# Tokens on ScalarE's DMA queue, one piece per partition, and a shift row read in PSUM, in an adaLN block with attention and MoE

## The chip, the cores and the metric

The kernel runs on one core of a Trainium2 chip, as one launch. The metric is the device time in microseconds, the median of the runs shown. A profile of one execution stands beside it.

## The reference, cut to what matters

The block has two batches of 512 tokens with 256 features. A conditioning vector per batch gives six modulation vectors, and the first layer norm is scaled and shifted by two of them (`ca`, `sa`) before an attention of additive kind; the second is scaled and shifted by two others before a mixture of 16 experts (6 per token) with a shared expert.

```python
mod = (_silu(L0_c) @ L0_wmod).reshape(L0_c.shape[0], 6, 1, -1)
sa, ca, ga, sb, cb, gb = (mod[:, 0], mod[:, 1], mod[:, 2], mod[:, 3], mod[:, 4], mod[:, 5])
...
h = _layernorm(x, axis=-1) * (1 + ca) + sa
x = x + ga * _L0_attn_ref(h, ...)          # its first step is a layer norm of h, with ln_g and ln_b
h = _layernorm(x, axis=-1) * (1 + cb) + sb
x = x + gb * _L0_ffn_ref(h, ...)
```

## The kernel before

All engine programs are written out by hand, each in its own order, and meet at semaphores; no planner orders anything. What matters here is the head of the kernel, the first ten microseconds or so, and how it leads into the rest.

*Data.* `xtok` holds the tokens, 128 to a tile, four tiles per batch, features along the free axis (`tok(b, t)`). `wmod` holds the 256 x 1536 modulation weights with the contraction on the partitions, as two halves `k`. `ROW_PRODUCTS` lists four products of TensorE, in the order `ca` and `sa` of batch 0, then of batch 1: each multiplies `cs_wide` (silu(c), repeated over 128 columns) with 256 columns of `wmod`, so that the same modulation row comes out on all 128 partitions in a PSUM bank (`row_ps`). The first two use the banks `u_ps[0]` and `u_ps[1]`.

*Loads.* SP's queue issues, in this order: `cT` (the conditioning vector), the `ca` columns of `wmod`, the first two token tiles of batch 0, the `sa` columns, the `ga` columns, all tokens of batch 1, the small vectors `vec`, five projection weights, the rest of `wmod`, three expert tiles, `xT`, the gate weights. ScalarE's queue issues token tiles 2 and 3 of batch 0 as its first instruction, then computes `cs` = silu(c) (L577). In HBM the tokens lie row by row, so a partition's share of two tiles is two pieces of 1 KB; the `wmod` columns are cut out of long rows, two pieces of 1 KB (or 3 KB) per partition.

*TensorE.* `rows(0)` waits for `cs_wide` and `ca_in`, `rows(1)` for `sa_in`; then come the `ga` modulation and `rows(2)`, `rows(3)` (L407, L422). After that the list `HEAD` of transposes and projections runs; each entry uses one of six PSUM banks in turn, and entry `q1`, which takes `u_ps[0]`, waits until all four rows have been copied (`rows_ready`). Entry `qa0` takes `u_ps[1]`.

*ScalarE.* `rows_out(n)` copies row `n` from PSUM into `ca_rows` (adding 1) or `sa_rows` (L663): rows 0 and 1 first, then the five `proj_high` (rounded copies of the projection weights, L589), then rows 2 and 3.

*VectorE.* In order: `cs_wide` (L995); `ln1_stats(0)`, bn_stats of four tiles (L731) and their moments (L737); `center(0)`, (x - mean) times the `ca` row (L761); `ln1(0)`, times 1/std plus the `sa` row (L770), then bn_stats and moments of the result; `ln1_stats(1)`; `normalize(1, 0)` (L783), which releases TensorE's transposes of batch 0; `center(1)`; and so on into the attention.

*GpSimd.* `inverse_std` adds eps (L272) and raises to the power -0.5 (L274), once the moments are ready; for batch 0 it comes first in its queue, twice, then the low parts of the projection weights.

After the attention, expert steps run in a loop bound by TensorE until the end.

Of the kernel before, what the change touches and what calls it, by code (L numbers as in the profile page):

```python
# [27 lines left out]
ALU = mybir.AluOpType  # L28
ACT = mybir.ActivationFunctionType
AX = mybir.AxisListType  # L30

P = 128
# [42 lines left out]
def adaln_block(nc, a):  # L75
    ctx = ExitStack()
    with ctx:
        def sb(name, shape, dt=F32):
            return ctx.enter_context(nc.sbuf_tensor(name, shape, dt))
# [10 lines left out]
        cT = sb("cT", [P, KD, B])  # L90
        cs = sb("cs", [P, KD, B])
        cs_wide = sb("cs_wide", [P, KD, B, P])
        wmod = sb("wmod", [P, KD, 6 * D])
        sa_rows = sb("sa_rows", [P, B, D])
        ca_rows = sb("ca_rows", [P, B, D])
        modT = sb("modT", [P, len(MOD_T), KD, B])
        gate_sign = sb("gate_sign", [P, 2, KD, B])
# [103 lines left out]

            return (name[:-1], int(name[-1])) if name[-1].isdigit() else (name, 0)

        x_tok = a["x"].rearrange("(t p) d -> p t d", p=P)

        block = ctx.enter_context(nc.Block())

# [1 line left out]
        @block.sync  # L209
        def _(sp):  # L210
            sp.dma_start(cT[:], a["cT"]).then_inc(c_in, 16)
            wmod_rows = a["wmod"].rearrange("(k p) n -> p k n", p=P)
            sp.dma_start(wmod[:, :, D:2 * D], wmod_rows[:, :, D:2 * D]).then_inc(ca_in, 16)
            sp.dma_start(xtok[:, 0:NT // 2, :], x_tok[:, 0:NT // 2, :]).then_inc(x_in[0], 16)
            sp.dma_start(wmod[:, :, 0:D], wmod_rows[:, :, 0:D]).then_inc(sa_in, 16)
            sp.dma_start(wmod[:, :, 2 * D:3 * D], wmod_rows[:, :, 2 * D:3 * D]).then_inc(ga_in, 16)
            sp.dma_start(xtok[:, NT:, :], x_tok[:, NT:, :]).then_inc(x_in[2], 16)
            sp.dma_start(vec[:], a["vec"]).then_inc(vec_in, 16)
            for j in range(len(PROJ)):
                sp.dma_start(aw[:, j, :], a["aw"][:, j, :]).then_inc(aw_in[j], 16)  # L220
            sp.dma_start(wmod[:, :, 3 * D:], wmod_rows[:, :, 3 * D:]).then_inc(wmod_in, 16)

            def load_tile(i, n):

                sp.dma_start(stage[:, n, :], a["tiles"][i]).then_inc(tile_in[n], 16)

            def spread_weights(s):

                b, t, n = s // STEPS, s % STEPS - SHARED_STEPS, s % CWIDE
                if t == 0:  # L230
                    sp.wait_ge(crow_out[b], 16)
                if s >= CWIDE:
                    sp.wait_ge(act_ready, s - CWIDE + 1)
                first = t * P // I
                cut = min((first + 1) * I - t * P, P)
                parts = ((0, cut, first), (cut, P, first + 1)) if cut < P else ((0, P // 2, first), (P // 2, P, first))
                for p0, p1, e in parts:
                    sp.dma_start(cwide[p0:p1, n, :],
                                 a["crows"][b, e:e + 1, :].to_broadcast([p1 - p0, S])).then_inc(cwide_in[n], 16)

            for i in range(STAGE):
                load_tile(i, i)
            sp.dma_start(xT[:], a["xT"]).then_inc(xT_in, 16)
            sp.dma_start(wgate[:], a["gateT"]).then_inc(gate_in, 16)
            for i in range(STAGE, STAGE + 1):
                sp.wait_ge(wl_ready, i - STAGE + 1)
                load_tile(i % STEPS, i % STAGE)
            for s in range(2 * STEPS):
                if not shared(s):
                    spread_weights(s)  # L250
                i = s + STAGE + 1
                if i < 2 * STEPS:
                    sp.wait_ge(wl_ready, i - STAGE + 1)
                    load_tile(i % STEPS, i % STAGE)
# [123 lines left out]
        def _(pe):  # L378
# [23 lines left out]
            def rows(n):  # L402

                b, col = ROW_PRODUCTS[n]
                pe.wait_ge(ca_in if col else sa_in, 16)
                for k in range(KD):
                    ins = pe.matmul(row_ps[n][:, 0:D], cs_wide[:, k, b, :], wmod[:, k, col:col + D],  # L407
                                    start=k == 0, stop=k == KD - 1)
                ins.then_inc(rows_done, 1)

# [4 lines left out]
            def modulation(names, landed, out):  # L415

                pe.wait_ge(landed, 16)
                for i, name in enumerate(names):
                    for m in range(KD):
                        o, c = (i * KD + m) * B, (2 + MOD_T[name]) * D + m * P  # L420
                        for k in range(KD):
                            ins = pe.matmul(out[:, o:o + B], wmod[:, k, c:c + P], cs[:, k, :],  # L422
                                            start=k == 0, stop=k == KD - 1)
                ins.then_inc(mod_done, 1)

# [96 lines left out]
            pe.wait_ge(consts_ready, 1)  # L522
            for g in HEAD[:-1]:
                if g == (0, "q1"):
                    pe.wait_ge(rows_ready, len(ROW_PRODUCTS))
                if g == (0, "v0"):

                    pe.wait_ge(inverted, 2)
                group(*g)
                if g == (1, "v1"):  # L530
                    modulation(["sb", "cb", "gb"], wmod_in, y_ps[1])
# [40 lines left out]

        @block.scalar
        def _(act):
            act.dma_start(xtok[:, NT // 2:NT, :], x_tok[:, NT // 2:NT, :]).then_inc(x_in[1], 16)
            act.wait_ge(c_in, 16)
            act.activation(cs[:], cT[:], ACT.Silu).then_inc(cs_ready, 1)  # L577

# [80 lines left out]
            def rows_out(n):  # L659
                b, col = ROW_PRODUCTS[n]  # L660
                act.wait_ge(rows_done, n + 1)
                rows, more = (ca_rows, 1.0) if col else (sa_rows, 0.0)
                act.activation(rows[:, b, :], row_ps[n][:, 0:D], ACT.Copy, bias=more).then_inc(rows_ready, 1)  # L663

            act.preload_act_table(ACT.Exp)
            for n in range(2):
                rows_out(n)
            for name in PROJ:
                proj_high(PROJ[name])
            for n in range(2, 4):  # L670
# [56 lines left out]
        def _(dve):  # L727
# [28 lines left out]
            def center(b):  # L756

                dve.wait_ge(var_ready[0], b + 1)
                dve.wait_ge(rows_ready, 2 * b + 1)
                for t in range(NT):  # L760
                    mark(dve.scalar_tensor_tensor(out=tok(b, t), in0=tok(b, t), scalar=mean(0, b, t),  # L761
                                                  in1=ca_rows[:, b, :], op0=ALU.subtract, op1=ALU.mult))

            def ln1(b):

                dve.wait_ge(rstd_ready[0], b + 1)
                dve.wait_ge(rows_ready, 2 * b + 2)
                settle()
                for t in range(NT):
                    mark(dve.scalar_tensor_tensor(out=tok(b, t), in0=tok(b, t), scalar=inv(0, b, t),  # L770
                                                  in1=sa_rows[:, b, :], op0=ALU.mult, op1=ALU.add))
                first = marked() - NT + 1
                for t in range(NT):
                    settle(first + t)
                    token_stats(b, t)
                moments(1, b)
# [352 lines left out]
```

## Time and profile before

| | |
|---|---|
| median of 3 runs | 309.16 us (309.04 to 312.16) |
| profiled execution | 308.13 us, of which the span of its instructions is 306.3 us |
| TensorE matmul busy | 273.9 us (89%) |
| VectorE busy | 214.7 us (70%) |
| ScalarE busy | 143.6 us (47%) |
| GpSimd busy | 143.8 us (47%) |
| DMA | 37.51 MB, mean 122 GB/s |

The shares are means over the whole span. TensorE's is that of the long expert loop. In the head (the first fortieth of the span is 7.66 us) the page shows TensorE at 3 tenths, VectorE at 3 tenths and the DMA engines at 7 tenths; in the second fortieth VectorE is at 9 tenths. Durations in the prediction come from the one profiled execution.

### The profile page before, as it was taken

The numbers are of one execution on the slowest core, as the hardware profiler recorded it, in microseconds if no ns is written. First come the engines' busy times: TensorE is split into PE (matmuls) and PEld (weight loads), VectorE is DVE, ScalarE is ACT, GpSimd is POOL, SyncE is SP. The second block draws the span as 40 slices with busy tenths as digits, with TensorE's granted clock in tenths as the row PEclk, the third lists the DMA queues.
The fourth block names the chain that finished last, engine by engine and source line by source line (L and its number), as shares of the span: only waits on it lengthen the run. The fifth ranks groups of instructions, "written<-read, shape, count | busy, mean of one in ns | idle before, by whom it ended". The sixth has DMA issues, their size and how long they took to land.

```text
span 306.3 us, 3707 instructions
## 1 busy us (share of the span) xinstructions
PE 273.9 (89%) x1156; PEld 215.3 (70%) x1156; DVE 214.7 (70%) x349; ACT 143.6 (47%) x221; POOL 143.8 (47%) x99
## 2 busy tenths in 40 slices
PE   3469454998889899999999999999999999999995
PEld 2337342786667667788888788788888888888883
DVE  3997998997488999799946866744545445545444
ACT  4524722353553436883454457654444454444430
POOL 1584387788144355475436244434444334444200
PEclk9956956695999999999999999999999999999998
DMA  7940002101014835356544433347455544453201
GB/s 237 396 174 1 0 0 65 40 0 51 4 51 109 240 121 171 89 152 189 163 153 126 162 100 123 105 142 211 154 167 171 169 154 136 148 164 120 68 2 68
DMA packets 18352, 37.51 MB, mean 122 GB/s; under 512 B 2944, under 2 KB 4736, under 8 KB 18208
## 3 DMA queue, kind: packets, MB, share of 16 engines
q1 hardware_dynamic: 17424, 35.95, 37.4%
q10 hardware_dynamic: 912, 1.38, 1.3%
q8 instruction: 7, 0.11, 0.2%
q14 instruction: 9, 0.07, 0.1%
HBM read 36.20 MB, written 1.11 MB: 122 GB/s over the span
## 4 chain that ended last, share of the span: by engine, by line
PE 66%; DVE 21%; issue 4%; DMA 3%; ACT 2%; POOL 2%; SPq 0%; DVEq 0%; ACTq 0%
PE bank L385 21%; PE bank L394 21%; PE bank L386 21%; DVE xtok L783 3%; DVE stats L731 2%; DVE mxl L748 1%; DVE xtok L770 1%; DMA cwide<-crows 1%; DMA xtok<-in_x 1%; PE bank L480 1%; DVE run L857 1%; DVE run L814 1%; DVE act_l L981 1%; POOL rstd L274 1%; DVE xtok L761 1%
## 5 line engine op out<-in xcount | busy, mean ns | idle before, releaser
L279 POOL TENSOR_TENSOR wl<-stage,wh 128x768 fp32r<-128x768 f32 x50 | 96.1, 1923 | 115.7 <-ACT wh L585 115.7
L385 PE MATMUL bank<-hh,wh 128*128 128x512 f32 x200 | 80.3, 401 | 3.1 <-DVE act_l L981 1.7
L386 PE MATMUL bank<-hh,wl 128*128 128x512 f32 x200 | 79.2, 396 | 0.0
L657 ACT ACTIVATE act_h<-bank 128x512 fp32r<-128x512 f32 x50 | 29.9, 598 | 83.1 <-DVE bank L974 83.0
L394 PE MATMUL bank<-hl,wh 128*128 128x512 f32 x200 | 62.9, 396 | 0.0
L969 DVE TENSOR_TENSOR bank<-bank,cwide 128x512 f32<-128x512 f32 x44 | 30.7, 697 | 39.8 <-PE bank L394 38.5
L981 DVE TENSOR_TENSOR act_l<-bank,act_h 128x512 fp32r<-128x512 f32 x50 | 34.2, 683 | 22.1 <-ACT act_h L657 22.0
L385 PEld LDWEIGHTS bank<-hh,wh 128*128 128x128 f32 x200 | 37.6, 188 | 14.3 <-DVE act_l L981 4.2
L394 PEld LDWEIGHTS bank<-hl,wh 128*128 128x128 f32 x200 | 37.5, 188 | 9.0
L386 PEld LDWEIGHTS bank<-hh,wl 128*128 128x128 f32 x200 | 37.6, 188 | 8.3
L585 ACT ACTIVATE wh<-stage 128x768 fp32r<-128x768 f32 x50 | 41.8, 840 | 0.0
L651 ACT ACTIVATE sg<-bank 128x512 f32<-128x512 f32 x50 | 29.9, 597 | 24.9 <-PE bank L394 24.6
L974 DVE TENSOR_TENSOR bank<-sg,bank 128x512 f32<-128x512 f32 x50 | 34.8, 696 | 9.1 <-DVEq L971 3.6
L385 PE MATMUL bank<-act_h,wh 128*128 128x512 f32 x100 | 39.4, 394 | 0.0
L386 PE MATMUL bank<-act_h,wl 128*128 128x512 f32 x100 | 39.4, 394 | 0.0
L394 PE MATMUL bank<-act_l,wh 128*128 128x512 f32 x100 | 39.0, 390 | 0.0
L385 PEld LDWEIGHTS bank<-act_h,wh 128*128 128x128 f32 x100 | 18.8, 188 | 4.5
L394 PEld LDWEIGHTS bank<-act_l,wh 128*128 128x128 f32 x100 | 18.8, 188 | 4.5 <-DVE act_l L981 0.2
L386 PEld LDWEIGHTS bank<-act_h,wl 128*128 128x128 f32 x100 | 18.8, 188 | 4.3
L783 DVE TENSOR_SCALAR xtok<-xtok,mv,rstd 128x256 f32<-128x256 f32 x16 | 11.8, 799 | 3.8 <-POOL rstd L274 3.8
L814 DVE RECIPROCAL run<-run 128x256 f32<-128x256 f32 x8 | 13.9, 1741 | 0.0
L385 PE MATMUL bank<-h2h,awh 128*128 128x512 f32 x12 | 7.4, 614 | 7.0 <-DVE run L860 6.6
(118 smaller groups left out, 319.7 us busy)
## 6 DMA issues: line engine op xcount, KB each, us to landing
stage<-in_tiles SPq DMA_DIRECT2D x50, 384.0 KB, 3.4
cwide<-crows SPq DMA_DIRECT2D x40, 128.0 KB, 3.4
cwide<-crows SPq DMA_DIRECT2D x8, 224.0 KB, 3.4
cwide<-crows SPq DMA_DIRECT2D x8, 192.0 KB, 3.4
qkv<-in_aw SPq DMA_DIRECT2D x5, 256.0 KB, 5.7
cwide<-crows SPq DMA_DIRECT2D x8, 160.0 KB, 3.5
xT<-in_xT SPq DMA_DIRECT2D x1, 1024.0 KB, 10.9
outT<-xT ACTq DMA_DIRECT2D x4, 256.0 KB, 3.4
```

Source lines behind the costliest of these rows:

```text
L279: pool.tensor_tensor(wl[:, r % RING, :], stage[:, r % STAGE, 0:WCOLS], wh[:, r % RING, 0:WCOLS], ALU.subtract).then_inc(wl_ready, 1)
L385: pe.matmul(out, wts_h[k], x_h[k], start=first and k == 0, stop=False)
L386: pe.matmul(out, wts_l[k], x_h[k], start=False, stop=False)
L394: ins = pe.matmul(out, wts_h[k], x_l[k], start=False, stop=last and k == n - 1)
L585: act.activation(wh[:, r % RING, :], stage[:, r % STAGE, :], ACT.Copy).then_inc(wh_ready, 1)
L651: act.activation(sg[:, r % 2, :], g_ps[r % 2][:], ACT.Silu).then_inc(silu_done, 1)
L657: act.activation(act_h[:, r % 3, :], u_ps[r % 2][:], ACT.Copy).then_inc(acth_ready, 1)
L783: dve.tensor_scalar(tok(b, t), tok(b, t), mean(ln, b, t), inv(ln, b, t), ALU.subtract, ALU.mult).then_inc(done, 1)
L814: last[m] = mark(dve.reciprocal(run[:, m, c], run[:, m, c]))
L969: dve.tensor_tensor(u, u, cwide[:, r % CWIDE, :], ALU.mult).then_inc(weighted, 1)
L974: dve.tensor_tensor(u, sg[:, r % 2, :], u, ALU.mult).then_inc(act_ready, 1)
L981: dve.tensor_tensor(act_l[:, r % 3, :], u_ps[r % 2][:], act_h[:, r % 3, :], ALU.subtract).then_inc(actl_ready, 1)
```

## The change

Both halves of batch 0's tokens are issued on ScalarE's queue, the first half first, ahead of the Silu; SP's queue loses that transfer, and the rest of it moves up by one place. The tokens are laid out on the host as [partition, tile, feature], and `wmod` as [partition, modulation vector, half, column], so that what one transfer brings to a partition is one piece. The shift row `sa` of batch 0 is no longer copied by ScalarE: `ln1(0)` reads it in PSUM, after `rows_done` (TensorE's own count) and not after `rows_ready`; `sa_rows` shrinks to one row, that of batch 1, and the counts of `rows_ready` are adapted.

```diff
-        wmod = sb("wmod", [P, KD, 6 * D])
-        sa_rows = sb("sa_rows", [P, B, D])
+        wmod = sb("wmod", [P, 6, KD, D])
+        sa_rows = sb("sa_rows", [P, D])
...
-        x_tok = a["x"].rearrange("(t p) d -> p t d", p=P)
+        x_tok = a["x"]
...
             sp.dma_start(cT[:], a["cT"]).then_inc(c_in, 16)
-            wmod_rows = a["wmod"].rearrange("(k p) n -> p k n", p=P)
-            sp.dma_start(wmod[:, :, D:2 * D], wmod_rows[:, :, D:2 * D]).then_inc(ca_in, 16)
-            sp.dma_start(xtok[:, 0:NT // 2, :], x_tok[:, 0:NT // 2, :]).then_inc(x_in[0], 16)
-            sp.dma_start(wmod[:, :, 0:D], wmod_rows[:, :, 0:D]).then_inc(sa_in, 16)
-            sp.dma_start(wmod[:, :, 2 * D:3 * D], wmod_rows[:, :, 2 * D:3 * D]).then_inc(ga_in, 16)
+            sp.dma_start(wmod[:, 1], a["wmod"][:, 1]).then_inc(ca_in, 16)
+            sp.dma_start(wmod[:, 0], a["wmod"][:, 0]).then_inc(sa_in, 16)
+            sp.dma_start(wmod[:, 2], a["wmod"][:, 2]).then_inc(ga_in, 16)
             sp.dma_start(xtok[:, NT:, :], x_tok[:, NT:, :]).then_inc(x_in[2], 16)
...
-                    ins = pe.matmul(row_ps[n][:, 0:D], cs_wide[:, k, b, :], wmod[:, k, col:col + D],
+                    ins = pe.matmul(row_ps[n][:, 0:D], cs_wide[:, k, b, :], wmod[:, col // D, k, :],
...
                 if g == (0, "q1"):
-                    pe.wait_ge(rows_ready, len(ROW_PRODUCTS))
+                    pe.wait_ge(rows_ready, len(ROW_PRODUCTS) - 1)
...
-            act.dma_start(xtok[:, NT // 2:NT, :], x_tok[:, NT // 2:NT, :]).then_inc(x_in[1], 16)
+            for n in range(2):
+                t = slice(n * NT // 2, (n + 1) * NT // 2)
+                act.dma_start(xtok[:, t, :], x_tok[:, t, :]).then_inc(x_in[n], 16)
             act.wait_ge(c_in, 16)
...
-            for n in range(2):
-                rows_out(n)
+            rows_out(0)
             for name in PROJ:
                 proj_high(PROJ[name])
...
             def ln1(b):
 
                 dve.wait_ge(rstd_ready[0], b + 1)
-                dve.wait_ge(rows_ready, 2 * b + 2)
+                dve.wait_ge(rows_ready, 3) if b else dve.wait_ge(rows_done, 2)
+                sa = sa_rows[:] if b else row_ps[1][:, 0:D]
                 settle()
                 for t in range(NT):
                     mark(dve.scalar_tensor_tensor(out=tok(b, t), in0=tok(b, t), scalar=inv(0, b, t),
-                                                  in1=sa_rows[:, b, :], op0=ALU.mult, op1=ALU.add))
+                                                  in1=sa, op0=ALU.mult, op1=ALU.add))
...
-        "x": tokens,
+        "x": np.ascontiguousarray(tokens.reshape(B * NT, P, D).transpose(1, 0, 2)),
...
-        "wmod": np.ascontiguousarray(x["L0_wmod"]),
+        "wmod": np.ascontiguousarray(x["L0_wmod"].reshape(KD, P, 6, D).transpose(1, 2, 0, 3)),
```

## Rows read from the trace of the kernel before

**Rows 1.** The page's chain that ended last: shares of the span by engine.

```profile
PE 66%; DVE 21%; issue 4%; DMA 3%; ACT 2%; POOL 2%; SPq 0%; DVEq 0%; ACTq 0%
```

**Rows 2.** Chain of waits in order of time, first 11 us: start us, us, what.

```profile
1.65 3.75 DMA xtok<-in_x
...
7.33 0.53 POOL var_eps L272
...
7.94 1.14 POOL rstd L274
...
9.10 1.67 DVE xtok L770 x4
```

**Rows 3.** Timeline, first 9 us: start us, us, engine, line, operation [idle before, releaser].

```profile
0.73 0.47 ACTq L575 DMA_DIRECT2D xtok<-in_x  x1
...
1.18 0.42 SPq L213 DMA_DIRECT2D wmod<-in_wmod  x1
1.23 1.28 ACT L577 ACT_TABLE_LOAD   x1 [1.23 <-PEq L1121]
...
3.19 0.20 ACT L577 ACTIVATE cs<-cT 128x4 f32<-128x4 f32 x1 [0.68 <-DMA cT<-in_cT]
...
3.43 0.43 DVE L995 COPY cs_wide<-cs 128x512 f32<-128x512 f32 x1 [3.43 <-ACT cs L577]
...
4.69 3.49 PE L407 MATMUL bank<-wmod,cs_wide 128*128 128x256 f32 x8 [4.69 <-DMA wmod<-in_wmod]
5.43 1.41 DVE L731 BATCH_NORM_STATS2 stats<-xtok 128x6 f32<-128x256 f32 x4 [1.57 <-DMA xtok<-in_x]
...
6.77 0.38 ACT L663 ACTIVATE ca_rows<-bank 128x256 f32<-128x256 f32 x1 [2.07 <-PE bank L407]
6.87 0.38 DVE L737 BATCH_NORM_AGGREGATE mv<-stats 128x2 f32<-128x6 f32 x4
...
7.28 1.67 DVE L761 SCALAR_TENSOR_TENSOR xtok<-xtok,mv,ca_rows 128x256 f32<-128x256 f32 x4
...
8.22 0.38 ACT L663 ACTIVATE sa_rows<-bank 128x256 f32<-128x256 f32 x1 [1.07 <-PE bank L407]
```

**Rows 4.** Windows of the head: stretch, busy us by engine, PEclk, DMA share, GB/s.

```profile
0.00:2.00 2.00, 0.00 (x0) 0.00 (x0) 0.00 (x0) 0.77 (x1) 0.80 (x9) 1.00 0.06 10
2.00:3.00 1.00, 0.00 (x0) 0.00 (x0) 0.00 (x0) 0.51 (x1) 0.00 (x0) 1.00 0.88 280
3.00:4.00 1.00, 0.00 (x0) 0.00 (x0) 0.43 (x1) 0.79 (x2) 0.00 (x0) 1.00 0.87 284
4.00:5.00 1.00, 0.31 (x1) 0.34 (x2) 0.00 (x0) 0.70 (x1) 0.00 (x0) 1.00 1.00 295
5.00:6.00 1.00, 1.00 (x3) 0.82 (x3) 0.57 (x2) 0.00 (x0) 0.00 (x0) 1.00 1.03 358
...
10.00:12.00 2.00, 0.80 (x4) 0.37 (x2) 2.00 (x6) 1.84 (x4) 0.00 (x0) 1.00 1.06 401
```

**Rows 5.** Transfers: us from issue to landing; first line wmod's four.

```profile
DMA to landing us min/median/max: 3.4/4.4/7.4
...
xtok<-in_x ACTq DMA_DIRECT2D x1, 256.0 KB, 3.1
...
cT<-in_cT SPq DMA_DIRECT2D x1, 2.0 KB, 2.4
```

**Rows 6.** VectorE multiplies of 128x512, by form: busy, mean ns of one | idle before.

```profile
L974 DVE TENSOR_TENSOR bank<-sg,bank 128x512 f32<-128x512 f32 x50 | 34.8, 696 | 9.1 <-DVEq L971 3.6 <-ACT sg L651 0.6 <-DVE bank L969 0.5
...
L842 DVE TENSOR_TENSOR qkv<-qkv 128x512 f32<-128x512 f32 x2 | 1.4, 675 | 0.0
L832 DVE TENSOR_TENSOR qkv<-qkv 128x512 f32<-128x512 f32 x2 | 1.3, 659 | 0.0
```

**Rows 7.** Windows of two later stretches: columns as in the windows above.

```profile
52.00:58.00 6.00, 5.39 (x13) 4.24 (x14) 4.36 (x3) 1.38 (x2) 3.37 (x3) 0.50 0.27 85
60.00:68.00 8.00, 8.00 (x49) 7.05 (x48) 7.86 (x7) 4.79 (x7) 6.88 (x6) 1.00 0.00 0
```

More of the change, by code:

```diff
@@ L220, in _ @@
                 sp.dma_start(aw[:, j, :], a["aw"][:, j, :]).then_inc(aw_in[j], 16)
-            sp.dma_start(wmod[:, :, 3 * D:], wmod_rows[:, :, 3 * D:]).then_inc(wmod_in, 16)
+            sp.dma_start(wmod[:, 3:], a["wmod"][:, 3:]).then_inc(wmod_in, 16)
             def load_tile(i, n):
@@ L419, in modulation @@
                     for m in range(KD):
-                        o, c = (i * KD + m) * B, (2 + MOD_T[name]) * D + m * P
+                        o, c = (i * KD + m) * B, slice(m * P, (m + 1) * P)
                         for k in range(KD):
-                            ins = pe.matmul(out[:, o:o + B], wmod[:, k, c:c + P], cs[:, k, :],
+                            ins = pe.matmul(out[:, o:o + B], wmod[:, 2 + MOD_T[name], k, c], cs[:, k, :],
                                             start=k == 0, stop=k == KD - 1)
@@ L661, in rows_out @@
                 act.wait_ge(rows_done, n + 1)
-                rows, more = (ca_rows, 1.0) if col else (sa_rows, 0.0)
-                act.activation(rows[:, b, :], row_ps[n][:, 0:D], ACT.Copy, bias=more).then_inc(rows_ready, 1)
+                rows, more = (ca_rows[:, b, :], 1.0) if col else (sa_rows[:], 0.0)
+                act.activation(rows, row_ps[n][:, 0:D], ACT.Copy, bias=more).then_inc(rows_ready, 1)
             act.preload_act_table(ACT.Exp)
-            for n in range(2):
-                rows_out(n)
+            rows_out(0)
             for name in PROJ:
@@ L758, in center @@
                 dve.wait_ge(var_ready[0], b + 1)
-                dve.wait_ge(rows_ready, 2 * b + 1)
+                dve.wait_ge(rows_ready, b + 1)
                 for t in range(NT):
```

## The prediction

> **What bounds the kernel now.** The page's chain, cut by engine, says that two thirds of what sets the end is TensorE work and a fifth VectorE work [rows 1]. The change touches only loads and layer-norm work of the first ten microseconds, so the question is whether that stretch lies on the path, and which of its waits ends last there.
>
> The chain of waits, read in order of time, answers the first part. It starts with the transfer of the first half of batch 0's tokens, issued at 1.65 and landed 3.75 us later; then come the four bn_stats and the moments (timed in [rows 3]), GpSimd's eps and power, and the second layer-norm step, L770, at 9.10 [rows 2]. What follows L770 is VectorE work back to back. So whatever moves 9.10 moves what comes after it, about one to one, as long as no other input is late.
>
> The timeline of that stretch answers the second. VectorE sat idle 1.57 us before its first bn_stats, waiting for tokens [rows 3]. That looks like the prize. But a second chain runs beside it: silu(c) at 3.19, cs_wide at 3.43, then the scale weights (columns D to 2D of wmod, "ca") landing, the row products on TensorE from 4.69, the copy ca_rows from 6.77 to 7.15, and only then the centering L761 at 7.28 [rows 3]. The moments were ready at 6.87 + 0.38 = 7.25. The two chains meet within 0.10 us of each other (7.25 against 7.15). Freeing one of them gains 0.1 us, and then the other one decides. Between the centering's end (7.28 + 1.67 = 8.95) and L770 another 0.15 us is spent waiting for GpSimd's power, which ended at 9.08 [rows 2].
>
> **The change, part by part.**
>
> *Tokens on ScalarE's queue.* The first half is issued at 0.73 in place of 1.65. The transfer that had this place took 3.1 us [rows 5], so tokens 0 and 1 land near 3.83, before VectorE is even done with cs_wide (3.86). The second half is issued at about 1.20, behind the first. ScalarE pays for it: one more issue of 0.47 us goes ahead of the Silu table load, which moves from 1.23 to 1.70 and ends at 2.98 in place of 2.51 [rows 3]. The load of cT lands at 0.73 + 2.4 = 3.13 [rows 3, 5], so silu(c) stays at 3.19; the cover left is 0.15 us, and if it were gone the cost would be what is over it. On SP's queue everything behind the tokens (sa, ga, batch 1's tokens, vec, the five projection weights, the rest of wmod, the tiles) is issued 0.5 us sooner; none of it is on the chain.
>
> *The contention with ca.* This is the term that decides. ca is still issued second on SP, at 1.18, and landed 3.4 us later, at 4.58 (the shortest of the four wmod transfers [rows 5]); TensorE starts at 4.69. Before, only 256 KB of tokens ran beside it. Now 512 KB do. I count bytes from the windows [rows 4]: 20 KB by 2.0 us, 300 by 3.0, 584 by 4.0, 879 by 5.0, 1237 by 6.0. The first token half and ca are 526 KB, a sum reached at 3.80; ca's landing at 4.58 is 0.78 behind it. After the change, the token queue starts 0.45 us (1.18 - 0.73) ahead of ca, some 126 KB at 280 GB/s. If the two queues then share evenly, ca is complete when the tokens have sent 126 + 262 = 388 KB, 650 KB in all. At the rate of before that is reached at 4.22, and ca lands at 5.00, 0.42 later. The larger pieces may raise the rate. In rows, transfers moved 401 GB/s from 10 to 12 us, where pieces of 2 KB and more ran; 280 to 295 from 2 to 5, with pieces of 1 KB; but 358 from 5 to 6, still with pieces of 1 KB [rows 4]. So piece size is not the whole of the slow start. Bounds: at 401 the 630 KB after 2.0 take 1.57 us and ca lands at 4.35 (0.23 sooner); the far end is that all the tokens pass ahead of ca, 788 KB, at 4.69 on the old curve, landing at 5.47 (0.89 later). I take 317, halfway between the rate of before (630 KB in 2.22 us is 284) and some 350 as seen from 5 to 6: 1.99 us, landing at 4.77, **+0.19 us**.
>
> The Trainium skill, "DMA: Bandwidth & Descriptors", section "Why small descriptors are slow (HBM only)", puts the price of a piece at about 3 cycles beside one cycle for each 32 bytes: 35 cycles for 1 KB and 67 for 2 KB, some 4.5% more rate. By it 284 would become 297, ca would land at 4.90, and the sum below would come out 0.13 us higher.
>
> *Behind ca.* Row product, copy and centering follow ca as before: 4.69 to 7.15 is 2.46 us, and the centering starts 0.03 behind the copy. With ca at the old time, the centering would start at 7.18 in place of 7.28 and end at 8.85. The moments are out of the way: with 317 GB/s all tokens (136 KB more, shared with sa, so 272) are sent by 4.85 and landed by about 5.6. The last two bn_stats end 0.7 later, the moments 0.4 later, at 6.7; the power ends 1.83 after them (7.25 to 9.08), at 8.5. So L770 starts behind the centering at 8.88 in place of 9.10: **-0.22 us**, plus what ca is late.
>
> *The shift row in PSUM.* It drops ScalarE's copy (8.22 to 8.60 [rows 3]) out of L770's wait. The copy ended before 9.10 already, so against the old time this is worth nothing; against an L770 at 8.88 or 9.1 it would not be late either. It decides only where L770 would start before 8.60, with ca over 0.28 us sooner and the copy not. TensorE's two products run without a gap from 4.69 to 8.18 [rows 3], so the second product's end (some 8.2 plus ca's shift) is no bound. ScalarE's next work waits for projection weights and gains nothing. In return, four operations read one operand in PSUM. Multiplies of 128x512 cost 696 ns with one such operand and 675 with none [rows 6]: 21 ns each, at half the length some 10. Ends: nothing, and 4 x 37 ns (were each as dear as 696 against the 659 of the cheapest such form [rows 6]; estimate), 0.15. I take **+0.06 us**.
>
> *Layouts alone.* wmod's new index order changes no matmul shape. The larger last part of wmod is first read far behind this stretch, after both batches' value projections, and batch 1's tokens come in pieces of 4 KB, sooner than before; both are worth nothing while the loads before them hold.
>
> **Sum:** +0.19 - 0.22 + 0.06 = +0.03 us. The profiled execution took 308.13 us, so 308.2; the median, 309.16, stands 1.03 above it, so **309.2 us**.
>
> **Rivals.**
>
> *Faster: the large pieces win.* At 401 GB/s, ca lands 0.23 sooner: -0.23 - 0.22 + 0.06 = -0.4, so 308.8. The floor is cs_wide's end at 3.86, 0.83 before TensorE's old start: -1.0 in all, 308.2. For it speak the 401 GB/s; against it, that the first microseconds were slow whatever ran. Even all 1.57 us of idle time and the 0.15 behind it would be 0.6% of the whole.
>
> *Slower: ca gives way to the tokens.* At the old rate, +0.42 - 0.22 + 0.06 = +0.3, 309.4; at the far ends +0.89 - 0.22 + 0.15 = +0.8, 310.0. It decides once ca lands later than 4.74. For it speaks that both queues filled the engines to a share of 0.87 and more from 2 us on [rows 4]. The Trainium skill ("DMA: Bandwidth & Descriptors", "Issuing engines are not separate DMA queues") says the same against the change: transfers of several engines interleave on the same DMA engines, and a second issuer saves only issue time.
>
> *Slower by more: TensorE's clock turns late.* The granted clock is 0.50 from 52 to 58 us and 1.00 from 60 to 68, with TensorE 8.00 us busy there [rows 7]; so full a TensorE sets the pace of that stretch, where projections of both batches run. If a small shift of the head let the clock rise 4 us later, those 4 us would do half the work: +2 us, 311.2; with the whole stretch slow, 317. The same luck could take 2 us out of it. For it: the level does change between two stretches in which TensorE had much the same to do. Against: the head moves by tenths, and the work that precedes each turn moves with it. Its point of decision is the clock between 58 and 60.
>
> *The change does nothing at all* would be the ca chain at the very same times: L770 at 8.88, 309.0, inside the forecast.
>
> **How the numbers follow.** Forecast (L770 within 0.25 us of 9.10): 0.55, 309.2. Faster rival: 0.2. ca gives way: 0.15. Clock late: 0.06, and early, 0.04. All but the last two lie within 1%, 3.1 us, which is about what a measurement of this kernel tells from no change (the three runs of before spread from 309.04 to 312.16). Half of the clock cases would cross it, and the spread of the runs adds some on both sides: faster 0.05, same 0.88, slower 0.07. The range takes in the two DMA rivals' ends, 308.2 and 310.0, and a part of the clock cases on both sides: 307.6 to 311.1.
>
> **What would show it.** In the changed profile: the first bn_stats at 3.9 in two pairs with a gap between them; TensorE's first row product at 4.7 to 4.9; the centering directly behind ca_rows; L770 at 9.0 to 9.2, behind the centering and not behind the power. A first row product before 4.4 means the faster rival, after 5.0 the slower one. A granted clock still 0.50 after 60 us means the clock. The forecast is wrong if L770 starts more than 0.5 us from 9.10, or if it doesn't and the end still moves by over 1 us.

## The result, and the profile after

The changed kernel took 312.16 us (median of 22 runs, 308.56 to 313.59), the kernel before 309.43 (22 runs, 307.86 to 312.16). The ratio is 1.0054, 95% interval 1.0028 to 1.0080: slower by about half a per cent, some 1.7 us, where no change was forecast, and the median lies above the forecast's range (307.6 to 311.1). The ratios leave out runs that took over 1.5% more than the fastest of the same kernel. The profiled execution took 311.75 us, its span is 309.9.

The chain of waits of the changed kernel begins elsewhere than before. Columns are start, duration (us), what:

```profile
1.18 5.25 DMA wmod<-in_wmod
...
6.57 2.06 PE bank L405 x4
8.65 0.39 ACT ca_rows L663
...
9.14 1.69 DVE xtok L760 x4
...
10.95 1.66 DVE xtok L770 x4
```

The scale weights ca were issued at 1.18, as in [rows 3], and took 5.25 us in place of 3.4 [rows 5]. TensorE's first row product starts at 6.57 (4.69 before), L770 at 10.95 (9.10 before [rows 2]). The token transfer that opened the chain before is gone from it, but not because the tokens are early. The timeline of the same stretch (start, duration, engine, line, operation):

```profile
0.72 0.90 ACTq L575 DMA_DIRECT2D xtok<-in_x  x2
1.66 1.28 ACT L577 ACT_TABLE_LOAD   x1 [1.66 <-PEq L1121]
3.98 0.20 ACT L577 ACTIVATE cs<-cT 128x4 f32<-128x4 f32 x1 [1.04 <-DMA cT<-in_cT]
5.21 0.75 DVE L730 BATCH_NORM_STATS2 stats<-xtok 128x6 f32<-128x256 f32 x2 [0.57 <-DMA xtok<-in_x]
7.57 0.75 DVE L730 BATCH_NORM_STATS2 stats<-xtok 128x6 f32<-128x256 f32 x2 [1.60 <-DMA xtok<-in_x]
```

Both token halves were issued within the first 1.62 us, and yet the first is used at 5.21 and the second at 7.57. Even the 2 KB of cT, issued at 0.73 as before, arrive 0.8 us later, so that silu(c) starts at 3.98 (3.19 before). ScalarE's table load ended at 2.94 and is not the reason; the wait is for the DMA. Everything in flight is late. The windows (stretch, busy us by engine, PEclk, DMA share, GB/s) say how late:

```profile
2.00:3.00 1.00, 0.00 (x0) 0.00 (x0) 0.00 (x0) 0.94 (x1) 0.00 (x0) 1.00 0.60 160
3.00:4.00 1.00, 0.00 (x0) 0.00 (x0) 0.00 (x0) 0.02 (x1) 0.00 (x0) 1.00 0.62 127
4.00:5.00 1.00, 0.00 (x0) 0.00 (x0) 0.43 (x1) 0.98 (x2) 0.00 (x0) 1.00 0.96 291
5.00:6.00 1.00, 0.00 (x0) 0.00 (x0) 0.75 (x2) 0.49 (x1) 0.00 (x0) 1.00 0.89 295
```

From 2 to 4 us the engines moved 160 and 127 GB/s, where they had moved 280 and 284 [rows 4], and they were busy for 0.6 of the time. This is not one queue giving way to another; the sum is halved.

That accounts for 1.85 us at L770. The span grew by 3.6. Something else has to have cost time too, and the windows show TensorE's clock low from 82 to 91 us (columns as above), where the kernel before had 1.00:

```profile
76.00:82.00 6.00, 3.03 (x14) 1.56 (x13) 4.60 (x7) 2.81 (x4) 2.63 (x2) 0.97 0.15 57
82.00:91.00 9.00, 9.00 (x30) 7.74 (x31) 2.98 (x13) 3.33 (x6) 0.99 (x1) 0.50 0.01 2
```

TensorE, busy for half of the six microseconds before, then works for 9 us at a granted clock of 0.50, the 1.2 GHz level.

### The profile page after: what moved, and what is told of

Read it like the earlier page. It is cut to its first block, busy times and chain, and to the rows that moved or that the text cites. A ratio compares the mean times of both kernels' runs of the same rounds, so it can differ in the third digit from the quotient of the medians.

```text
span 309.9 us, 3706 instructions
## 1 busy us (share of the span) xinstructions
PE 276.7 (89%) x1156; PEld 218.8 (71%) x1156; DVE 214.1 (69%) x349; ACT 143.6 (46%) x220; POOL 143.5 (46%) x99
## 4 chain that ended last, share of the span: by engine, by line
PE 63%; DVE 22%; POOL 5%; issue 3%; DMA 3%; ACT 1%; SPq 0%; DVEq 0%; POOLq 0%; ACTq 0%
PE bank L383 20%; PE bank L392 20%; PE bank L384 20%; DVE xtok L783 4%; DVE run L857 2%; DMA wmod<-in_wmod 2%; PE bank L478 2%; DVE xtok L760 1%; DVE run L808 1%; DVE mxl L747 1%; DVE xtok L770 1%; DVE stats L730 1%; POOL wl L277 1%; DVE run L860 1%; DVE run L814 1%
## 5 line engine op out<-in xcount | busy, mean ns | idle before, releaser
L383 PE MATMUL bank<-hh,wh 128*128 128x512 f32 x200 | 81.3, 407 | 1.4 <-ACT hh L610 0.6
L384 PE MATMUL bank<-hh,wl 128*128 128x512 f32 x200 | 80.3, 402 | 0.0
L392 PE MATMUL bank<-hl,wh 128*128 128x512 f32 x200 | 64.0, 402 | 0.0
L383 PEld LDWEIGHTS bank<-hh,wh 128*128 128x128 f32 x200 | 38.3, 192 | 11.9 <-DVE act_l L981 1.4
L392 PEld LDWEIGHTS bank<-hl,wh 128*128 128x128 f32 x200 | 38.3, 192 | 9.2
L384 PEld LDWEIGHTS bank<-hh,wl 128*128 128x128 f32 x200 | 38.3, 191 | 8.6
L783 DVE TENSOR_SCALAR xtok<-xtok,mv,rstd 128x256 f32<-128x256 f32 x16 | 12.7, 857 | 3.8 <-POOL rstd L272 3.8
L445 PE MATMUL bank<-ident,xtok 128*128 128x128 f32 x32 | 6.9, 327 | 8.1 <-DVE xtok L783 8.1
```

What stands on the lines that cost most here:

```text
L383: pe.matmul(out, wts_h[k], x_h[k], start=first and k == 0, stop=False)
L384: pe.matmul(out, wts_l[k], x_h[k], start=False, stop=False)
L392: ins = pe.matmul(out, wts_h[k], x_l[k], start=False, stop=last and k == n - 1)
L783: dve.tensor_scalar(tok(b, t), tok(b, t), mean(ln, b, t), inv(ln, b, t), ALU.subtract, ALU.mult).then_inc(done, 1)
```

## The experiments

Theories after the first profile: **two queues** (tokens on both queues slow the first transfers), **layout** (the new arrangement in HBM does), **chance** (this one execution had a slow start). For the clock: a consequence of the late head, or chance of the execution. In the tables and texts below, "start" is the first row product of TensorE, which follows ca's landing.

### The same kernel again

> The changed kernel, unchanged, for a second profile. In the first one the scale weights (ca) landed 5.2 us after their issue, the DMA engines moved only 144 GB/s from 2 to 4 us (282 before), cT landed after 3.2 us (2.4 before), and L770 started at 10.95 (9.10 before). Theory 'chance' (the first transfers start early or late from one execution to the next): ca lands after some 3.6 us this time and L770 starts near 9.1. Theories 'two queues' and 'layout' (the change itself slows the first transfers): ca lands again after 5 us or more, cT after 3 us, L770 at 10.5 to 11.

Median 312.17 us (10 runs), ratio 1.0069 (1.0022 to 1.0115). The second profile has 154 and 123 GB/s from 2 to 4 us, cs at 4.07, the start at 6.78, L770 at 11.16: the slow start is the kernel's own, "chance" falls. But its profiled execution took 309.34 us, 2.4 less than the first one, with a head 0.2 us later. The windows of this second profile:

```profile
76.00:82.00 6.00, 4.88 (x21) 3.19 (x20) 4.52 (x7) 3.06 (x5) 2.58 (x3) 0.85 0.16 54
82.00:91.00 9.00, 9.00 (x46) 7.30 (x45) 5.40 (x21) 4.92 (x8) 3.67 (x2) 1.00 0.10 32
```

From 82 to 91 the clock is 1.00, and TensorE gets 46 matmuls done in place of 30. The router's 16 products and the store that follows are read from the timeline and the chain of the first profile,

```profile
82.80 3.43 PE L478 MATMUL bank<-wgate,hf 128*128 128x16 f32 x16
...
97.50 1.61 DMA crows<-crow
```

and from those of the second:

```profile
81.69 1.85 PE L478 MATMUL bank<-wgate,hf 128*128 128x16 f32 x16
...
95.04 1.60 DMA crows<-crow
```

One kernel, two executions: the one with the low stretch is 2.46 us later at the store of the combine weights, and 2.4 later in the span (309.9 against 307.5), though its head was 0.2 us earlier.

The kernel before had a clock of 1.00 from 82 to 91 too. Its store, and the load behind it,

```profile
92.97 1.60 DMA crows<-crow
...
95.14 3.78 DMA cwide<-crows
```

stand beside the same load in the second profile of the changed kernel:

```profile
97.20 3.05 DMA cwide<-crows
```

The store is 2.07 us later (95.04 against 92.97), as L770 is (11.16 against 9.10, 2.06): up to there a late head is carried on whole. The load of `cwide` then took 0.73 us less, and the span is only 1.2 us longer (307.5 against 306.3). That load took from 2.94 to 4.50 us in the profiles of this case in which it is on the chain, so the span of one profile doesn't tell what a late head costs.

A third profile of the changed kernel, taken further below, had TensorE busy for 3.32 of the six microseconds from 76 to 82, much as the first (3.03), and then a clock of 1.00 from 82 to 91. How busy TensorE was in that stretch does not decide by itself whether the low one follows.

### The three parts alone

The queue move alone (old layouts, sa row copied):

```diff
-            sp.dma_start(xtok[:, 0:NT // 2, :], x_tok[:, 0:NT // 2, :]).then_inc(x_in[0], 16)
...
-            act.dma_start(xtok[:, NT // 2:NT, :], x_tok[:, NT // 2:NT, :]).then_inc(x_in[1], 16)
+            for n in range(2):
+                t = slice(n * NT // 2, (n + 1) * NT // 2)
+                act.dma_start(xtok[:, t, :], x_tok[:, t, :]).then_inc(x_in[n], 16)
```

> Before, with the queue move alone: both halves of batch 0's tokens on ScalarE's queue, old layouts, sa row copied. Theory 'two queues': the slow start is here: under 200 GB/s from 2 to 4 us, ca landed 5 us after its issue, L770 near 10.9, the median about 1.5 us above before. Theory 'layout': the start is as before, 280 GB/s, ca gives way a little (4.8 to 5.0), L770 at 9.0 to 9.4, the median within 0.5 us of before.

Median 308.52 us, ratio 0.9978 (0.9932 to 1.0025). Its timeline:

```profile
4.66 3.75 PE L406 MATMUL bank<-wmod,cs_wide 128*128 128x256 f32 x8 [4.66 <-DMA wmod<-in_wmod]
5.34 0.75 DVE L732 BATCH_NORM_STATS2 stats<-xtok 128x6 f32<-128x256 f32 x2 [0.97 <-DMA xtok<-in_x]
9.04 1.67 DVE L771 SCALAR_TENSOR_TENSOR xtok<-xtok,rstd,sa_rows 128x256 f32<-128x256 f32 x4
```

No slow start: "two queues" falls as a cause by itself. ca lands as before, the second token half is used at 5.34.

The layouts alone (cut to the host's arrays; the loads and products are indexed to match, as in the changed kernel):

```diff
-        "x": tokens,
+        "x": np.ascontiguousarray(tokens.reshape(B * NT, P, D).transpose(1, 0, 2)),
...
-        "wmod": np.ascontiguousarray(x["L0_wmod"]),
+        "wmod": np.ascontiguousarray(x["L0_wmod"].reshape(KD, P, 6, D).transpose(1, 2, 0, 3)),
```

> Before, with the layouts alone: tokens and modulation weights in one piece per partition and transfer, queues as before, sa row copied. Theory 'layout' (pieces with a pitch of 8 or 12 KB between partitions are read more slowly from HBM at the start than rows that lie side by side): under 200 GB/s from 2 to 4 us, ca landed 5 us after its issue, L770 near 10.9, the median about 1.5 us above before. Theory 'two queues': 280 GB/s or more, ca landed by 4.6, L770 at 9.0 to 9.2, the median as before or up to 0.3 us below.

212 GB/s from 2 to 4 us, cs at 4.27, start at 5.33, L770's counterpart at 10.02. The direction is that of "layout", the size is less than it expected (under 200 GB/s, L770 near 10.9): the start is 0.64 us later, where the changed kernel's is 1.88 later. L770 itself says little here, as it waited for tokens first used at 6.34. The median, 309.27, is within the noise of before (0.9965, 0.9919 to 1.0012), so the rate, cT and the start show the cause and the runs do not.

The PSUM row alone:

> Before, with batch 0's shift row read in PSUM alone: all theories expect the start as before, L770 at 9.1 with four operations of together 1.67 us or up to 0.15 more, and the median within 0.3 us of before.

Median 308.69 us, 0.9976 (0.9925 to 1.0028). The four operations took 1.66 us, 1.67 before: the operand in PSUM costs nothing that can be seen. L770 stood at 9.65, since the first tokens were used at 5.98 in this one profile, with loads that are those of before. That is how far a head wanders with no cause of the change in it.

### Tokens or modulation weights

Each layout alone, on the kernel before.

> Before, with the tokens' layout in HBM alone ([partition, tile, feature]: a transfer brings 2 KB to a partition, and the pieces of two partitions lie 8 KB apart). The layouts together slowed the start (212 GB/s from 2 to 4 us, ca landed 4.1 us after its issue, cT 3.5). Theory 'pitch of the tokens' (pieces 8 KB apart are read slowly): under 220 GB/s again, cT over 3 us, L770 at 9.8 to 10.1. Theory 'pitch of wmod' (the 12 KB between partitions): start as before, L770 at 9.1. Theory 'size' (2 KB pieces block the shared engines longer): half of the slow-down, L770 at 9.5.

Median 310.70 us, 1.0040 (0.9995 to 1.0085). The timeline with the tokens' layout:

```profile
4.77 0.20 ACT L577 ACTIVATE cs<-cT 128x4 f32<-128x4 f32 x1 [2.31 <-DMA cT<-in_cT]
5.96 3.75 PE L407 MATMUL bank<-wmod,cs_wide 128*128 128x256 f32 x8 [5.96 <-DMA wmod<-in_wmod]
10.34 1.67 DVE L770 SCALAR_TENSOR_TENSOR xtok<-xtok,rstd,sa_rows 128x256 f32<-128x256 f32 x4
```

> Before, with wmod's layout alone ([partition, vector, half, column]: a transfer brings 2 KB to a partition, 12 KB apart). Theory 'pitch of the tokens': start as before, ca landed by 4.6, L770 at 9.1 or earlier. Theory 'pitch of wmod': ca landed 4 us or more after its issue, L770 at 9.8 to 10.1. Theory 'size': half of the slow-down, L770 at 9.5.

Median 308.75 us, 0.9971 (0.9934 to 1.0008), 313 GB/s from 2 to 4 us, cs at 3.19, start at 4.72. The tokens' layout alone makes the slow start (151 GB/s), and wmod's does not. The start of 5.96 is 1.27 us later than before, in the changed kernel 1.72 to 2.09; whether the queue move adds the difference or single profiles differ that much was not tested. One expectation missed: with wmod's layout L770 still stood at 9.99, since SP's token transfer, which comes behind ca there, was used only at 6.32. In this order of loads the tokens are late now and then, as in the PSUM row's profile; that wmod's layout has no share in this one is not shown.

### Size of the pieces, or their step

The changed kernel with each transfer's block contiguous in HBM, pieces of 2 KB as before:

```diff
-        x_tok = a["x"]
+        x_tok = a["x"].rearrange("c p t d -> p c t d")
+        wmod_in_hbm = a["wmod"].rearrange("n p k d -> p n k d")
...
-        "x": np.ascontiguousarray(tokens.reshape(B * NT, P, D).transpose(1, 0, 2)),
+        "x": np.ascontiguousarray(tokens.reshape(2 * B, 2, P, D).transpose(0, 2, 1, 3)),
...
-        "wmod": np.ascontiguousarray(x["L0_wmod"].reshape(KD, P, 6, D).transpose(1, 2, 0, 3)),
+        "wmod": np.ascontiguousarray(x["L0_wmod"].reshape(KD, P, 6, D).transpose(2, 1, 0, 3)),
```

> The changed kernel, with the same 2 KB pieces per partition and transfer, but the pieces of one transfer side by side in HBM (each 256 KB block contiguous) in place of 8 or 12 KB apart. Theories of a pitch: the slow start goes away: 280 GB/s or more from 2 to 4 us, ca landed by 4.7, L770 at 9.0 or earlier, the median 0.5 to 3 us under the changed kernel. Theory 'size': nothing changes, ca lands after 5 us or more, L770 at 10.5 to 11.

Start at 4.87, L770 at 9.24, 315 GB/s from 2 to 4 us. Pieces of 2 KB are not slow in themselves. They are faster: the windows from 3 to 5 us of this kernel,

```profile
3.00:4.00 1.00, 0.00 (x0) 0.00 (x0) 0.38 (x2) 0.60 (x2) 0.00 (x0) 1.00 1.00 387
4.00:5.00 1.00, 0.13 (x1) 0.16 (x1) 0.71 (x3) 0.89 (x1) 0.00 (x0) 1.00 1.06 402
```

against those of the queue move alone, the same order of loads with 1 KB pieces:

```profile
3.00:4.00 1.00, 0.00 (x0) 0.00 (x0) 0.72 (x3) 0.97 (x3) 0.00 (x0) 1.00 1.08 340
4.00:5.00 1.00, 0.34 (x1) 0.37 (x2) 0.37 (x2) 0.55 (x1) 0.00 (x0) 1.00 1.07 337
```

Over these two microseconds together, four profiles with 2 KB pieces and no slow start (this one, one at 8.25 KB and two at 9 KB, below) have 388 to 395 GB/s, two with 1 KB pieces (the queue move, and the next kernel) 339 and 361: 7 to 17% more. By the rule quoted in the prediction (the Trainium skill, "DMA: Bandwidth & Descriptors", "Why small descriptors are slow (HBM only)") it would be some 4.5%; the measured gain is larger, though wmod's pieces also lie elsewhere in HBM. The median was 310.03 us (1.0006, 0.9969 to 1.0043), as 6 of its 12 executions had the low clock.

The changed kernel with both layouts undone:

> The changed kernel with the old layouts (queue move and PSUM row alone). All theories that blame the layout expect the start of the queue move alone: about 290 GB/s, ca landed by 4.7, L770 at 8.9 to 9.0, and a median at or up to 0.7 us below before. If the slow start needs something else of the change, ca lands after 5 us or more.

Median 308.55 us, 0.9991 (0.9960 to 1.0022). Its timeline:

```profile
4.78 3.75 PE L406 MATMUL bank<-wmod,cs_wide 128*128 128x256 f32 x8 [4.78 <-DMA wmod<-in_wmod]
...
9.15 1.66 DVE L771 SCALAR_TENSOR_TENSOR xtok<-xtok,rstd,bank 128x256 f32<-128x256 f32 x4
```

This is the kernel that the prediction's sum described: start 0.09 later than before, L770 0.05 later.

Then 1 KB of unused memory behind each partition's tokens, and nothing else:

```diff
-        x_tok = a["x"]
+        x_tok = a["x"][:, 0:B * NT, :]
...
-        "x": np.ascontiguousarray(tokens.reshape(B * NT, P, D).transpose(1, 0, 2)),
+        "x": np.ascontiguousarray(np.concatenate([tokens.reshape(B * NT, P, D).transpose(1, 0, 2), np.zeros((P, 9 - B * NT, D), np.float32)], axis=1)),
```

> The changed kernel with 1 KB of unused bytes behind each partition's tokens in HBM, so that the 2 KB pieces of two partitions lie 9 KB apart in place of 8. Nothing else differs, and the pieces are spread over more memory, not less. Theory 'step' (a step of exactly 8 KB brings the pieces onto the same parts of HBM): the slow start goes away, cT lands within 2.7 us, ca by 4.9, L770 at 9.0 to 9.4, the runs about 1.5 us under the changed kernel. Theory 'spread' (pieces spread over 1 MB cost more than pieces in one 256 KB block, because of what is touched for the first time): as slow as the changed kernel or slower, ca lands after 6 us, L770 at 10.9 or later.

Median 308.49 us, 0.9986 (0.9944 to 1.0028). Window from 2 to 4 us and timeline:

```profile
2.00:4.00 2.00, 0.00 (x0) 0.00 (x0) 0.46 (x2) 1.62 (x3) 0.00 (x0) 1.00 0.98 326
```

```profile
3.30 0.20 ACT L577 ACTIVATE cs<-cT 128x4 f32<-128x4 f32 x1 [0.36 <-DMA cT<-in_cT]
...
4.87 3.75 PE L405 MATMUL bank<-wmod,cs_wide 128*128 128x256 f32 x8 [4.87 <-DMA wmod<-in_wmod]
...
9.24 1.66 DVE L770 SCALAR_TENSOR_TENSOR xtok<-xtok,rstd,bank 128x256 f32<-128x256 f32 x4
```

The slow start is gone, with the pieces spread over more memory than in the changed kernel. "Spread" falls; the step of 8 KB between the tokens' pieces is the cause (wmod's pieces kept their 12 KB here). Three more steps:

> The changed kernel with the tokens of two partitions 16 KB apart in HBM (8 KB of unused bytes behind each). Theory 'step': at least as slow as 8 KB, ca lands after 6.4 us, perhaps some us later, L770 at 11 or more. Theory 'spread': twice the memory touched, slower again by about what 8 KB cost over the compact layout (1.5 to 2 us), L770 near 12 to 13. This run alone does not tell them apart; beside the 9 KB one it says how the price grows.

> The changed kernel with 256 bytes of unused memory behind each partition's tokens (8.25 KB from one partition's pieces to the next). Theory 'exactly 8 KB' (pieces fall on the same parts of HBM only when the step is a multiple of a large power of two): the slow start goes away as with 9 KB, cT within 2.7 us, ca by 4.9, L770 at 9.0 to 9.4. Theory 'near 8 KB' (a small shift leaves neighbouring pieces on the same parts): still slow, ca after 5.5, L770 over 10.

> The changed kernel with the tokens as [batch, partition, tile, feature], 4 KB from one partition's pieces to the next. Theory 'power of two': slow too, between the compact layout and 8 KB, ca landed at 5.2 to 6, L770 at 9.6 to 10.3. Theory '8 KB and up' (only a step of 8 KB or more hits): as the compact layout, ca by 4.9, L770 at 9.0 to 9.4.

| from one partition's tokens to the next | GB/s, 2 to 4 us | start | L770 | median of the runs, us |
|---|---|---|---|---|
| 2 KB (contiguous block) | 315 | 4.87 | 9.24 | 310.03 |
| 4 KB | 291 | 5.55 | 9.93 | 309.48 |
| 8 KB (changed kernel, three profiles) | 144, 139, 143 | 6.57, 6.78, 6.41 | 10.95, 11.16, 10.80 | 312.16, 312.17, 310.23 |
| 8.25 KB | 314 | 4.88 | 9.26 | 308.81 |
| 9 KB (two profiles) | 326, 315 | 4.87, 4.93 | 9.24, 9.31 | 308.49, 308.78 |
| 16 KB | 235 | 5.65 | 10.03 | 309.65 |

The medians mix executions of different clock, so they rank these kernels less well than the head does (see the next section). 256 unused bytes per partition are enough, as "exactly 8 KB" said. 4 and 16 KB are slow too, in one profile each, by less than 8. For 16 KB both theories had expected at least the price of 8, and both missed; why it costs less is open. So are what in HBM the step collides with, and why batch 1's tokens, at the same step but in 4 KB pieces, did no visible harm: the changed kernel moved 403 GB/s from 6 to 8 us.

### The clock

The kernel before with batch 0's bn_stats done twice:

```diff
+                for t in range(NT if b == 0 else 0):
+                    settle()
+                    token_stats(b, t)
                 moments(0, b)
```

> Before, with batch 0's four bn_stats done twice, so that the head is late by some 1.4 us on VectorE alone and the loads are as before. Theory 'carried on' (a late head costs its own lateness at the end, and by itself raises the share of executions in which TensorE's granted clock is low from 82 to 91 us): runs without that stretch at about 310.2, and the stretch in half of the runs or more (19 of 32 with the changed kernel, 19 of 66 with the kernel before). Theory 'unrelated' (the stretch comes by chance of the execution and has nothing to do with the head): runs without it at about 310.2, the stretch in 3 or 4 of 12.

L770 moved to 11.74, 2.64 us later than before (the tokens themselves came late, at 6.22). The median rose to 310.48 (1.0039, 0.9999 to 1.0079), and three of twelve executions were over 311 us. By that count it is no more than usual, which would say for "unrelated"; but six of the twelve had a mean granted clock under 0.9365, the split used below, and that would say for "carried on". So this run does not decide. To see whether the share is a matter of the step, the changed kernel and its 9 KB form ran again side by side:

> The changed kernel again, for the share of executions with the low stretch (19 of 32 so far). Theory 'late head': over half of the executions again, two groups of times near 310.0 and 312.9. Theory 'chance': about a quarter (26 of 101 with the kernel before).

> The 9 KB form again, beside it. Theory 'late head': a quarter to two fifths of the executions low (5 of 12 so far), two groups near 308.2 and 311.0. Theory 'chance': the same share as the changed kernel's.

310.23 us (1.0031, 0.9991 to 1.0071) and 308.78 (0.9965, 0.9921 to 1.0010); 3 of 12 and 4 of 12 executions had a low mean clock. In this pair the share does not follow the step. All executions with a listed clock, split at a mean granted clock of 0.9365:

| kernel | over 0.9365: number, median us | under: number, median us |
|---|---|---|
| before | 127, 308.78 | 42, 311.26 |
| changed | 22, 310.03 | 22, 312.92 |
| changed, 9 KB | 15, 308.13 | 9, 311.01 |
| ca first (below) | 17, 307.79 | 7, 310.73 |

For each kernel the medians of the two groups are 2.5 to 2.9 us apart. The mean clock is only a stand-in for the stretch from 82 to 91 us: the six profiles with a mean of 0.927 or 0.928 all had 0.50 to 0.63 there, all others 0.67 or more, among them two whose mean is under the split (that of before on which the prediction stood, 0.936, and the first with 9 KB, 0.932); and 15 of the 127 executions of before over the split took more than 311 us all the same. At about equal clock the changed kernel is 1.25 us (310.03 - 308.78) and 1.66 us (312.92 - 311.26) slower than before, and 1.90 and 1.91 us slower than its own form with 9 KB, whose L770 is 1.5 to 1.9 us earlier. So the step of 8 KB costs the runs about what it costs the head. The first comparison had 13 of its 22 executions in the low group, which is why its median is 312.16. Whether the changed kernel falls there more often is not settled: 13 of 22 and 6 of 10, then 3 of 12; together 22 of 44, against 42 of 169 before.

### A version that may be better, and the kernel before again

With fast loads, ca is what L770 waits for. So ca alone goes on ScalarE's queue, the tokens follow cT on SP, in the contiguous layout and with the PSUM row:

```diff
-            for n in range(2):
-                t = slice(n * NT // 2, (n + 1) * NT // 2)
-                act.dma_start(xtok[:, t, :], x_tok[:, n]).then_inc(x_in[n], 16)
+            act.dma_start(wmod[:, 1], wmod_in_hbm[:, 1]).then_inc(ca_in, 16)
...
-            sp.dma_start(wmod[:, 1], wmod_in_hbm[:, 1]).then_inc(ca_in, 16)
+            for n in range(2):
+                t = slice(n * NT // 2, (n + 1) * NT // 2)
+                sp.dma_start(xtok[:, t, :], x_tok[:, n]).then_inc(x_in[n], 16)
```

> A version meant to be better: the compact layout, the sa row in PSUM, and the scale weights ca alone on ScalarE's queue as its first transfer, the tokens of batch 0 in two halves on SP behind cT. If the path through ca is what sets L770 once the loads are fast, ca lands near 3.9, TensorE's row products start at 4.0, L770 starts at 8.2 to 8.6, and the runs without the low stretch lie 0.3 to 0.8 us under before. If the transfers only change places, the tokens land late by as much, L770 at 9.0 to 9.4, and the median stays.

Median 307.97 us, 0.9951 (0.9912 to 0.9989). Its timeline:

```profile
4.14 2.08 PE L408 MATMUL bank<-wmod,cs_wide 128*128 128x256 f32 x4 [4.14 <-DVE cs_wide L996]
...
8.55 1.66 DVE L771 SCALAR_TENSOR_TENSOR xtok<-xtok,rstd,bank 128x256 f32<-128x256 f32 x4
```

TensorE's first product now waits for cs_wide, no longer for ca. A second measurement, with the kernel before beside it:

> The version with ca alone on ScalarE's queue and the compact layout, again: L770 at 8.4 to 8.7, the ratio to before at 0.993 to 0.998, runs without the low stretch near 307.8.

L770 at 8.45; median 309.07 with 5 of 12 executions in the low group, 0.9989 (0.9949 to 1.0029), above the ratio that was expected. The head's gain repeats, and at equal clock the two measurements together are 1.0 us under before (307.79 against 308.78); of the two intervals only the first excludes no change. It beats the changed kernel clearly (310.03 at equal clock).

> The kernel before, unchanged, for a second profile. Theory 'typical': the first bn_stats at 5.4, L770 at 9.1. Theory 'lucky start': the first tokens land at 5.9 to 6.2 as in the three kernels with the same loads, L770 at 9.5 to 9.9; then the queue move alone is worth 0.4 to 0.8 us of head, and not the 0.1 that the first profile shows.

First bn_stats at 5.40, start at 4.88, L770 at 9.26, median 308.91 (1.0007, 0.9968 to 1.0045). So the profile on which the prediction stood was no single case. But the PSUM row's kernel and the one with doubled bn_stats have the same loads, and there the first tokens were used at 5.98 and 6.22: of four profiles with these loads two are like it. Whether the queue move is worth more than 0.1 us of head over many executions stays open.

## Why the prediction was wrong, step by step

*What bounds the kernel.* Held in the main. The two chains meet at the centering, and ca's decides: in the changed kernel the centering starts at 9.14, behind ca_rows, while the moments were ready at 8.73 (bn_stats to 8.32, moments 8.35 to 8.73). "About one to one" held as far as the store of the combine weights (+2.07 for +2.06), and the load behind it, 3.78 us before and 2.94 to 4.50 in other profiles, then changes it by up to 0.8 us either way.

*Tokens on ScalarE's queue.* Held for the queue move alone and with the PSUM row: first tokens used at 3.63 and 3.88, second half at 5.34 and 5.35. Missed in the changed kernel, at 5.21 and 7.57. silu(c) did not stay at 3.19: not for the table load, which the prediction watched, but since cT came 0.8 us late.

*Layouts alone.* This is the step that failed. They were costed at nothing and, in the term of ca, at a gain. The prediction asked how long a piece is and never how far apart two pieces lie. Before, 256 KB of tokens stood side by side; after, they were 128 pieces at exactly 8 KB. The trace of before had no such transfer, and the term was bounded only by other orders of the bytes. In its place the runs showed half the rate from 2 to 4 us, a start 1.7 to 2.1 us later, and 1.9 us in the runs against the form with 9 KB. L770 at 10.95 lies more than 0.5 us from 9.10, a sign of being wrong that the prediction had named. The miss of the range took the clock as well: the 9 of the 22 executions over the split have a median of 310.04, inside it.

*The contention with ca.* +0.19 us was taken, 0.89 was the far end. Without the layouts the start moved by +0.09; with them by +1.88, +2.09 and +1.72 in three profiles. The far end let all tokens pass ahead of ca, but at the old rate; with the rate of the first 2 us halved, it was no bound.

*Behind ca: -0.22.* From TensorE's start to L770 it was 9.10 - 4.69 = 4.41 us before and 10.95 - 6.57 = 4.38 after, 4.37 without the layouts. The second profile of before has 4.38 as well, so no gain is shown. The estimate let each step start 0.03 us after the one it waits for. In the changed kernel the centering starts 0.10 behind the end of the copy (8.65 + 0.39 = 9.04 to 9.14), and L770 0.12 behind the end of the centering (10.83 to 10.95), as it waits for VectorE's own count.

*The shift row in PSUM: +0.06.* Measured 1.66 against 1.67: nothing.

*The sum,* +0.03 at L770, came out for the kernel without the layouts (+0.05 measured), but by luck, with errors of opposite sign: ca less late than taken (0.09 for 0.19), the PSUM row free (0 for 0.06), and the shorter path worth less (at most 0.04 for 0.22). Two profiles of before differ by 0.16 at L770, so +0.05 is not told from nothing.

*The rivals.* "ca gives way" had the right sign and the wrong mechanism: nothing gave way, all transfers slowed. Its far end of +0.8 is less than half of +1.85. The clock rival named the right size (2 us; 2.5 measured) at the wrong place (58 to 60 us; 82 to 91) and a chance of 0.06 for something that a quarter of the executions of before already had, 42 of 169. The three runs shown held a hint of it, 312.16 beside 309.04 and 309.16. The range should have held two groups.

The Trainium skill, "DMA: Bandwidth & Descriptors", section "Latency and other measured facts", reports copies between HBM tensors that ran at 207 GB/s with a row step of 512 KiB, at 164 with 2 MiB and at 103 with 4 MiB, where a pad of 4 KiB restored the rate and one of 192 bytes did not. Carried on to smaller steps, by an estimate from these figures, a step of 8 KB would be harmless. Here it halved the rate from 2 to 4 us (144 GB/s against 315 in a contiguous block), and 256 bytes of pad restored it (314). The kind of loss agrees, the step at which it begins and the pad that it takes do not; for transfers like these the measurement decides.

## What to carry to other kernels

When a layout on the host is changed, work out the step between the pieces of a transfer as well as their length, and keep it off 4, 8 and 16 KB for the first loads of a kernel: a contiguous block or 256 unused bytes did it here. A late load that the change didn't touch (cT, 2 KB) was a sign at 8 KB that the whole start is slow; at 4 and 16 KB cT came in time (silu(c) at 3.02 and 3.29), so look at the GB/s of the first windows and at the load that the chain waits for. Where a kernel's times come in two groups, split the runs by the granted clock before comparing medians, and give the second group its share in the range.

## What the runs showed of the hardware that was not expected

- A step of 8 KB between 2 KB pieces halves the rate from 2 to 4 us; 8.25 and 9 KB do not; 4 and 16 KB cost some 0.7 to 0.8 us at L770 (9.93 and 10.03 against 9.24, one profile each).
- Pieces of 2 KB moved 388 to 395 GB/s from 3 to 5 us in four profiles, pieces of 1 KB in the same order of loads 339 and 361 in two.
- One program, two executions: the granted clock from 82 to 91 us was 0.50 in one and 1.00 in the other, and their spans differ by 2.4 us.
- At equal clock the 9 KB form is 0.65 us faster than the kernel before (308.13 against 308.78), though its L770 is no earlier (9.24 and 9.31 against 9.10 and 9.26). Where that comes from was not found.
